# Attention and routed experts on eight cores: expert rows transposed by DMA, three places of x in the second pass, new first and last tiles

## The chip, the cores and the metric

The kernel runs on the eight cores of one Trainium2 chip, each on one of eight sequences. The cores exchange nothing. The metric is the device time of one execution in microseconds, which is that of the slowest core. An interval on a ratio is a 95% interval.

## The reference

For one core x has 4096 rows of 1024 numbers (32 row tiles of 128).

```python
xn = layernorm(x)                       # no weights
Q, K, V = xn @ Wq.T + bq, xn @ Wk.T + bk, xn @ Wv.T + bv
attn = softmax(Q @ K.T / 32) @ V
chosen = argmax(xn @ gate_w.T)          # one of 8 experts for each row
ffn = xn + xn @ expert_w[chosen].T
out = x + attn + ffn
```

## The kernel before

Every engine has its own program, written out by hand, and semaphores order them. The stages are:

- **First pass (V).** SyncE loads a tile of x (`xin`, six places). VectorE takes its mean and variance (`stat`, one tile each for the first four, then pairs; `GROUPS`, `STAT_AFTER`). ScalarE turns them into the factor `rstd` (`small`), GpSimd makes the bias `nmr`, and ScalarE writes the normalized tile `xnb` (`norm`, four places). TensorE transposes it into PSUM (`turn`), ScalarE copies it to `xnT` (`keep`), and TensorE multiplies it by Wv (`vmm`, L982). VectorE adds the bias and keeps V (L572).
- **Folded matrix and queries.** TensorE makes M from Wq and Wk (L1022) and the bias products (`vb`, `cq`), then 64 products that replace Q (L1050); ScalarE evicts them (L893) once `vb` is there. VectorE meanwhile computes three of the seven router differences for each tile of x (`pass1`, L551), and copies `vb` and `cq` out of PSUM after its tenth tile (L602, L604).
- **Attention, steps c from -20 to 262.** In step c TensorE does `pv(c)` (weights times V, 8 matmuls, L1081) and `scores(c + 20)` (32 matmuls of 256 columns, L1066). ScalarE copies the scores from PSUM into `ring` (L945), VectorE takes the running maximum (L640) and subtracts the final one (`sub`, L662), ScalarE takes the exponential (L957), GpSimd sums it (`psum`, L422 to L431). There are two halves of PSUM for scores, so `scores(j)` waits for the maximum of j-2. A block is 16 steps; at its end ScalarE scales two row tiles into `stag` (L934), and GpSimd adds them to the output in HBM by an accumulating DMA (`add_out`, L446).
- **Second pass over x, steps -16 to 88.** VectorE computes the other four router differences (`unit2`, L551), five units in four steps. x comes again by DMA into `px`, which has two places. When the four units of a tile are done ScalarE (`base`) writes the normalized row in bf16 to `xn2` (L875) and x + xn in place (L879); SyncE stores both (L365, L367), waits until the store of the place has landed, and loads the next tile but one into it (L355).
- **Routing, steps 90 to 99** (`route`): ranks by matmul and VectorE, giving the lists `perm` and `widx`.
- **Experts, from step 104.** 39 tiles of rows. The time of each is written in half steps: `half(n)` for the transposes of tile n, two half steps later the first half of the expert product, four half steps later the second (`T_AT`, `H0_AT`, `H1_AT`). GpSimd gathers the rows (`xg`, L460) and two halves of the weights of 1 MB each (`We`, L452), TensorE transposes the rows into `pE` (`turn_xg`, L1090), ScalarE copies them to `xgT` (`evict_x`, L909), TensorE multiplies (L1098), ScalarE evicts (L916), and GpSimd scatters with accumulation into the output (L468). `xg`, `xgT`, `We` and `pE` have one place each.

The job of an even half step 2c stands in TensorE's program between `pv(c)` and `scores(c + 20)`, that of an odd one behind the scores.

## Time and profile before

| | us |
|---|---|
| median of 3 runs | 1543.04 |
| lowest and highest | 1528.17 and 1547.13 |
| the profiled execution | 1537.65 |
| span of its slowest core (core 4) | 1536.0 |
| the other seven cores | 1509.4 to 1520.3 |

The profiled execution took 1.65 us more than the span of its slowest core, and is 5.4 us below the median. The page of the profile is that of core 4. Rows of the profile name the line of the kernel, the engine, the operation and its output and inputs. PE is TensorE, PEld its weight loads, DVE VectorE, ACT ScalarE, POOL GpSimd, SP SyncE; a q behind a name is the engine's queue of DMA issues.

### The profile page before, as it was taken

How to read it: one execution, taken by the hardware profiler on the slowest of the kernel's cores; microseconds unless marked ns; L12 is line 12 of the kernel's file. 1: busy time of each engine (PE TensorE's matmuls, PEld its weight loads, DVE VectorE, ACT ScalarE, POOL GpSimd, SP SyncE). 2: the span in 40 equal slices, each digit the busy share in tenths (PEclk: the TensorE clock that was granted, in tenths of full speed). 3: DMA queues.
4: the chain of work that ended last, by engine and by line, in shares of the span. 5: the costliest groups of instructions: out<-in, count | busy, mean ns of one | idle time of the engine just before them, and what ended most of it. 6: DMA issues, size and time to landing. Idle time of an engine off the chain costs nothing.

```text
span 1536.0 us, 24981 instructions; the slowest of 8 cores (1509.4 to 1536.0 us)
## 1 busy us (share of the span) xinstructions
PE 1400.3 (91%) x9042; PEld 849.8 (55%) x9042; DVE 769.4 (50%) x1111; ACT 608.2 (40%) x772; POOL 568.4 (37%) x523
## 2 busy tenths in 40 slices
PE   4799969999978988978988999999999999999984
PEld 2355444447645655645655666666666666666541
DVE  2687488834766877758866323222323232322400
ACT  3566213334525544544532434343434343434331
POOL 1002000000324444433425454645455555545572
PEclk9899978888989999989999999999999999999997
DMA  9577956623656675766413476767667676757696
GB/s 221 141 167 157 157 154 184 202 96 119 134 146 138 178 153 145 188 147 158 142 49 90 131 200 174 183 167 195 163 197 177 182 194 183 185 159 202 173 230 162
DMA packets 58616, 250.45 MB, mean 163 GB/s; under 512 B 7584, under 2 KB 7968, under 8 KB 47968
## 3 DMA queue, kind: packets, MB, share of 16 engines
q0 software_dynamic: 29056, 152.32, 44.3%
q1 hardware_dynamic: 25408, 81.86, 17.2%
q10 hardware_dynamic: 4032, 14.68, 2.8%
q8 instruction: 74, 1.21, 0.3%
q14 instruction: 46, 0.38, 0.1%
HBM read 202.17 MB, written 87.29 MB: 188 GB/s over the span
## 4 chain that ended last, share of the span: by engine, by line
PE 66%; DMA 13%; DVE 7%; ACT 5%; DVEq 3%; issue 3%; POOL 1%; ACTq 0%; SPq 0%; POOLq 0%
PE pO L1081 20%; PE pS L1066 20%; PE pE L1098 8%; DMA px<-x 8%; PE pO L1050 5%; PE pO L982 5%; DVE dump L551 4%; DMA out<-px 3%; PE pS L1050 2%; PE pS L982 2%; DVEq L639 2%; ACT stag L934 2%; DVE run L640 1%; PE pE L1090 1%; DMA out<-ye,perm 1%
## 5 line engine op out<-in xcount | busy, mean ns | idle before, releaser
L1066 PE MATMUL pS<-Qb,xnT 128*128 128x256 bf16 x4096 | 500.1, 277 | 24.8 <-DVE run L640 23.2
L1081 PE MATMUL pO<-V,ring 128*128 128x512 bf16 x2048 | 497.9, 386 | 6.6 <-ACT stag L934 5.9
L1066 PEld LDWEIGHTS pS<-Qb,xnT 128*128 128x128 bf16 x4096 | 405.8, 99 | 133.3 <-issue 34.4
L640 DVE TENSOR_TENSOR run<-run,pS 128x512 f32<-128x512 f32 x240 | 165.1, 688 | 452.2 <-ACT ring L945 441.1
L945 ACT COPY ring<-pS 128x512 f32<-128x512 f32 x256 | 149.4, 584 | 546.0 <-PE pS L1066 534.3
L1081 PEld LDWEIGHTS pO<-V,ring 128*128 128x128 bf16 x2048 | 200.8, 99 | 221.8 <-issue 27.6
L551 DVE SCALAR_TENSOR_TENSOR dump<-px,nmean,G 128x1024 uint8<-128x1024 f32 x192 | 266.2, 1387 | 81.9 <-DMA px<-x 63.9
L425 POOL TENSOR_TENSOR acc<-acc,ring 128x512 f32<-128x512 f32 x112 | 156.9, 1401 | 264.9 <-ACT ring L957 264.8
L422 POOL TENSOR_TENSOR acc<-ring 128x512 f32<-128x512 bf16 x16 | 20.9, 1306 | 374.0 <-ACT ring L957 374.0
L662 DVE TENSOR_TENSOR ring<-ring,pM 128x1024 f32<-128x1024 f32 x128 | 154.7, 1213 | 4.1 <-issue 2.2
L428 POOL TENSOR_TENSOR acc<-acc,ring 128x512 f32<-128x512 f32 x112 | 149.8, 1338 | 16.1
L957 ACT ACTIVATE ring<-ring,cst_s 128x1024 bf16<-128x1024 f32 x128 | 147.5, 1153 | 20.1 <-DVE ring L662 20.1
L1098 PE MATMUL pE<-We,xgT 128*128 128x512 bf16 x624 | 150.0, 384 | 4.2 <-ACT xgT L909 2.9
L1050 PE MATMUL pO<-xnT,Mt 128*128 128x512 bf16 x352 | 94.5, 437 | 8.5 <-ACT Qb L893 8.5
L452 POOL DMA_INDIRECT We<-s_W,widx x78 | 74.8, 960 | 72.8 <-PE pE L1098 53.7
L1098 PEld LDWEIGHTS pE<-We,xgT 128*128 128x128 bf16 x624 | 61.3, 99 | 65.5 <-issue 8.7
L982 PE MATMUL pO<-Wv,xnT 128*128 128x512 bf16 x352 | 83.4, 389 | 0.0
L916 ACT COPY ye<-pE 128x512 f32<-128x512 f32 x78 | 45.7, 586 | 76.3 <-PE pE L1098 75.1
L1050 PEld LDWEIGHTS pO<-xnT,Mt 128*128 128x128 bf16 x352 | 38.2, 109 | 62.6 <-issue 57.4
L468 POOL DMA_INDIRECT out<-ye,perm x39 | 63.1, 1618 | 20.8 <-issue 11.3
L982 PEld LDWEIGHTS pO<-Wv,xnT 128*128 128x128 bf16 x352 | 34.2, 100 | 38.9 <-issue 3.3
L460 POOL DMA_INDIRECT xg<-s_xnb,perm x39 | 39.6, 1015 | 28.9 <-PE pE L1090 13.7
(126 smaller groups left out, 888.2 us busy)
## 6 DMA issues: line engine op xcount, KB each, us to landing
px<-x SPq DMA_DIRECT2D x64, 512.0 KB, 4.2
xin<-x SPq DMA_DIRECT2D x32, 512.0 KB, 5.2
s_W<-ewp POOLq DMA_DIRECT2D x32, 512.0 KB, 8.4
out<-px SPq DMA_DIRECT2D x32, 512.0 KB, 4.5
out<-stag POOLq DMA_DIRECT2D x32, 512.0 KB
s_xnb<-xn SPq DMA_DIRECT2D x32, 256.0 KB, 4.9
s_Q<-Qst ACTq DMA_DIRECT2D x14, 512.0 KB, 4.6
Qb<-s_Q ACTq DMA_DIRECT2D x14, 512.0 KB, 3.8
```

The costliest lines, as they stand in the source:

```text
L425: g.tensor_tensor(acc[:], acc[:], P0, op=Alu.add).then_inc(p_add, 1)
L428: g.tensor_tensor(acc[:], acc[:], P1, op=Alu.add).then_inc(p_sum, 1)
L551: v.scalar_tensor_tensor(dump[:], xt, nmean[:, i:i + 1], row, op0=Alu.add, op1=Alu.mult, accum_out=out)
L640: v.tensor_tensor(run[:], run[:], ps, op=Alu.max).then_inc(v_max, 1)
L662: v.tensor_tensor(s4, s4, pM[:, 256:512].unsqueeze(1).to_broadcast([128, 4, 256]), op=Alu.subtract).then_inc(v_sub, 1)
L945: a.copy(slot(j), pS[:, (j % 2) * 512:(j % 2 + 1) * 512]).then_inc(a_S, 1)
L957: a.activation(dst, src, Act.Exp, bias=ZERO, scale=1.0 / 32.0).then_inc(a_P, 1)
L982: mm = t.matmul(pX[i % 3][:, h * 512:(h + 1) * 512], xnT4[:, i, dc, :], Wv[:, dc * D + h * 512:dc * D + (h + 1) * 512], start=(dc == 0), s ...
L1050: mm = t.matmul(bank[k % 6], Mt[:, dc * D + j * 128:dc * D + (j + 1) * 128], xnT4[:, 4 * gq:4 * gq + 4, dc, :], start=(dc == 0), stop=(dc ...
L1066: mm = t.matmul(pS[:, o:o + 256], xnT4[:, 2 * k + kt, dc, :], Qb4[:, b % 2, dc, :], start=(dc == 0), stop=(dc == 7))
L1081: mm = t.matmul(pO[q][:, h * 512:(h + 1) * 512], ptile(c, kt, q), V3[:, 2 * k + kt, h * 512:(h + 1) * 512], start=(k + kt == 0), stop=(k = ...
L1098: mm = t.matmul(pE[:], xgT[:, dc * 128:(dc + 1) * 128], We[:, h * 4096 + dc * 512:h * 4096 + (dc + 1) * 512], start=(dc == 0), stop=(dc == 7))
```

## The change

- **Expert rows.** `turn_xg` and `evict_x` are gone. SyncE waits for `xg` and for the second half of the tile before, and issues eight DMAs of 128x128 that transpose from SBUF to SBUF. `expert` waits for all eight, and so does the next gather of rows.
- **Pace.** `half(n)` grows by 29/4 half steps for each tile, 8 before. The last tile stands at half step 484 instead of 513. `LAST` becomes 256.
- **Normalized rows.** They are stored from `xnb` in the first pass, on SyncE's queue; `norm` waits for the store of its place. `xn2` and its ScalarE instruction are gone.
- **Second pass.** `px` has three places. The units begin at step -20. The loads of `G2` go to ScalarE's queue, ahead of the evictions of M.
- **First tiles.** ScalarE makes `nmr` itself for the first four tiles, VectorE copies their transposes to `xnT`, and the statistics of tiles 4 and 5 come before the first eviction of V. The fourth transpose stands between the fourth and fifth chunk of Wv, that of tile 4 behind the product of tile 3.
- **Bias products.** ScalarE copies `vb` and makes `cq`, right behind the evictions of M.
- **End.** The last block isn't scaled into `stag`. SyncE reads its rows back from the output once all scatters have landed, VectorE adds the scaled product (`fin`), and SyncE stores them, one row tile after the other. The accumulating DMAs of the other blocks stand behind a weight gather while experts run.

```diff
-G0 = -16
+G0 = -LEAD
-    return 2 * C0 + 1 + 8 * n
+    return 2 * C0 + 1 + 29 * n // 4
-STAT_AFTER = {2: 4, 3: 5, 4: 6, 5: 7}
+STAT_AFTER = {2: 5, 3: 6, 4: 7}
-    px = at("px", [128, 2 * D], F32, ZB)
-    xn2 = at("xn2", [128, 2 * D], BF16, ZB + 8192)
+    px = at("px", [128, 3 * D], F32, ZB)
+    fin = at("fin", [128, 2 * D], F32, ZB)
...
@@ SyncE
+            def store_xn(i):
+                p = i % 4
+                sy.dma_start(s_xnb[i * 128:(i + 1) * 128, :],
+                             xnb[:, p * D:(p + 1) * D]).then_inc(st_xnb[p], 16)
             for i in range(NT - 6):
                 x_used(i)
                 load_x(i + 6)
+                store_xn(i)
...
             for i in range(NT):
-                p = i % 2
+                p = i % 3
                 sy.wait_ge(a_base, i + 1)
                 sy.dma_start(out_h[i * 128:(i + 1) * 128, :],
                              px[:, p * D:(p + 1) * D]).then_inc(st_base[p], 16)
-                sy.dma_start(s_xnb[i * 128:(i + 1) * 128, :],
-                             xn2[:, p * D:(p + 1) * D]).then_inc(st_xnb[p], 16)
-                if i + 2 < NT:
-                    load_rx(i + 2)
+                if i + 3 < NT:
+                    load_rx(i + 3)
...
+            for n in range(NX):
+                sy.wait_ge(ld_xg, 16 * (n + 1))
+                if n >= 1:
+                    sy.wait_ge(t_H, 2 * n)
+                for dc in range(8):
+                    sy.dma_start(xgT[:, dc * 128:(dc + 1) * 128],
+                                 xg[:, dc * 128:(dc + 1) * 128],
+                                 transpose=True).then_inc(ld_xT, 16)
+            sy.wait_ge(t_H, 2 * NX)
+            for p in range(2):
+                sy.wait_ge(st_y[p], 16 * ((NX + 1 - p) // 2))
+            for q in range(2):
+                sy.dma_start(fin[:, q * D:(q + 1) * D],
+                             out_h[S - 256 + q * 128:S - 128 + q * 128, :]).then_inc(ld_fin, 16)
+            for q in range(2):
+                sy.wait_ge(v_fin, q + 1)
+                sy.dma_start(out_h[S - 256 + q * 128:S - 128 + q * 128, :],
+                             fin[:, q * D:(q + 1) * D]).then_inc(st_fin, 16)
@@ GpSimd
             def gather_x(n):
                 if n >= 1:
-                    g.wait_ge(t_xT, n)
+                    g.wait_ge(ld_xT, 128 * n)
@@ VectorE
             for k in range(4):
                 stat(k)
+            for i in range(4):
+                v.wait_ge(t_tp, i + 1)
+                v.tensor_copy(xnT[:, i * D:(i + 1) * D], (pMb, pEb)[i % 2][:]
+                              ).then_inc(v_xnT, 1)
+            stat(4)
...
-                if i == 9:
-                    v.wait_ge(t_vb, 1)
-                    v.tensor_copy(vb[:], pM[:, 0:9])
-                    v.drain()
-                    v.tensor_scalar(cq[:], pM[:, 16:48], vb[:, 8:9], None,
-                                    op0=Alu.add).then_inc(v_vb, 1)
+            v.wait_ge(a_cq, 1)
...
+            v.wait_ge(ld_fin, 32)
+            for q in range(2):
+                v.wait_ge(t_last, q + 1)
+                v.scalar_tensor_tensor(fin[:, q * D:(q + 1) * D], pO[q][:], linv[:, q:q + 1],
+                                       fin[:, q * D:(q + 1) * D], op0=Alu.mult,
+                                       op1=Alu.add).then_inc(v_fin, 1)
@@ ScalarE
             def norm(i):
...
                 if i >= 4:
                     a.wait_ge(t_tp, i - 3)
+                    a.wait_ge(st_xnb[i % 4], 16 * (i // 4))
...
             def base(i):
-                p = i % 2
                 a.wait_ge(v_rd, i + 1)
-                if i >= 2:
-                    a.wait_ge(st_xnb[p], 16 * (i // 2))
-                xp = px[:, p * D:(p + 1) * D]
-                a.activation(xn2[:, p * D:(p + 1) * D], xp, Act.Identity,
-                             bias=nmr[:, i:i + 1], scale=rstd[:, i:i + 1]
-                             ).then_inc(a_xn2, 1)
-                a.wait_ge(a_xn2, i + 1)
+                xp = px[:, (i % 3) * D:(i % 3 + 1) * D]
                 a.activation(xp, xp, Act.Identity, bias=nmr[:, i:i + 1],
                              scale=rs1[:, i:i + 1]).then_inc(a_base, 1)
-            a.wait_ge(v_vb, 1)
+            a.wait_ge(t_vb, 1)
+            a.copy(vb[:], pM[:, 0:9]).then_inc(a_vb, 1)
+            a.wait_ge(a_vb, 1)
+            a.activation(cq[:], pM[:, 16:48], Act.Identity, bias=vb[:, 8:9],
+                         scale=1.0).then_inc(a_cq, 1)
@@ TensorE
-            def turn_xg(n):
...
             def expert(n, h):
                 t.wait_ge(ld_w[h], 16 * (n + 1))
-                t.wait_ge(a_xT, n + 1) if h == 0 else t.wait_ge(a_y, 2 * n + 1)
+                t.wait_ge(ld_xT, 128 * (n + 1))
+                if n + h:
+                    t.wait_ge(a_y, 2 * n + h)
```

TensorE's program in the expert stage, one tile and the begin of the next. pE<-identb,xg are the transposes, pE<-We,xgT a half of the expert product, pO<-V,ring `pv`, pS<-Qb,xnT `scores`. Before:

```order
L1098 MATMUL pE<-We,xgT 128x512 x8
L1081 MATMUL pO<-V,ring 128x512 x8
L1066 MATMUL pS<-Qb,xnT 128x256 x16
L1081 MATMUL pO<-V,ring 128x512 x8
L1066 MATMUL pS<-Qb,xnT 128x256 x16
L1090 MATMUL pE<-identb,xg 128x128 x8
L1081 MATMUL pO<-V,ring 128x512 x8
L1066 MATMUL pS<-Qb,xnT 128x256 x16
L1098 MATMUL pE<-We,xgT 128x512 x8
```

And of the changed kernel, from the second half of one tile to both halves of the next:

```order
L1142 MATMUL pE<-We,xgT 128x512 x8
L1131 MATMUL pO<-V,ring 128x512 x8
L1106 MATMUL pS<-Qb,xnT 128x256 x16
L1131 MATMUL pO<-V,ring 128x512 x8
L1106 MATMUL pS<-Qb,xnT 128x256 x16
L1131 MATMUL pO<-V,ring 128x512 x8
L1142 MATMUL pE<-We,xgT 128x512 x8
L1106 MATMUL pS<-Qb,xnT 128x256 x16
L1131 MATMUL pO<-V,ring 128x512 x8
L1142 MATMUL pE<-We,xgT 128x512 x8
```

The transposes are gone from TensorE, and from the second half of a tile to the first half of the next there are five pieces of attention, where there were six and the transposes. (At one tile in four it is six pieces.)

SyncE's queue in the second pass, in a row. Before:

```order
L365 DMA out<-px 128x1024
L367 DMA s_xnb<-xn_64 128x1024
L355 DMA px<-x 128x1024
L365 DMA out<-px 128x1024
L367 DMA s_xnb<-xn_64 128x1024
```

And of the changed kernel, with what follows at the end of the pass:

```order
L374 DMA out<-px 128x1024
L362 DMA px<-x 128x1024
L374 DMA out<-px 128x1024 x3
L380 DMA rc_s<-rc 128x288
L381 DMA tri_s<-tri 128x256
L390 DMA_TRANSPOSE xgT<-xg 128x128 x312
```

The store of the normalized rows has moved to the first pass, and 312 transposing DMAs follow the second.

## Rows read from the trace of the kernel before

**Rows 1.** The page's fourth part: the chain that ended last, shares by line.

```profile
PE pO L1081 20%; PE pS L1066 20%; PE pE L1098 8%; DMA px<-x 8%; PE pO L1050 5%; PE pO L982 5%; DVE dump L551 4%; DMA out<-px 3%; PE pS L1050 2%; PE pS L982 2%; DVEq L639 2%; ACT stag L934 2%; DVE run L640 1%; PE pE L1090 1%; DMA out<-ye,perm 1%
```

**Rows 2.** Spans and granted clock of two cores.

```profile
core 1: 1520.3 us, clock 0.962
...
core 4: 1536.0 us, clock 0.942
```

**Rows 3.** Who waited for whom: us in total, times, longest.

```profile
DVE dump L551 <- DMA px<-x: 82.0, 14, 11.9
...
PE pS L1066 <- DVE run L640: 23.2, 14, 5.8
```

**Rows 4.** Stages: length, busy us (instructions) of PE, PEld, DVE, ACT, POOL, clock, DMA share, GB/s.

```profile
45.00:160.00 115.00, 111.45 (x664) 56.42 (x663) 88.23 (x143) 66.84 (x80) 14.54 (x36) 0.98 0.76 166
...
395.00:470.00 75.00, 63.71 (x420) 41.95 (x421) 54.87 (x75) 33.24 (x40) 30.43 (x25) 0.93 0.60 135
...
1024.00:1096.00 72.00, 71.76 (x488) 46.14 (x486) 21.21 (x29) 28.17 (x38) 37.97 (x34) 1.00 0.71 183
...
1460.00:1536.00 76.00, 50.27 (x236) 22.46 (x234) 0.17 (x1) 18.03 (x22) 38.33 (x35) 0.84 0.80 194
```

**Rows 5.** Timeline of the first tiles: start, us, [idle before <- releaser].

```profile
37.88 2.64 DVE L536 BATCH_NORM_STATS2 st<-xin 128x6 f32<-128x512 f32 x4
...
43.89 1.01 PE L973 MATMUL pM<-identb,xnb 128*128 128x128 bf16 x8 [8.83 <-ACT xnb L818]
...
57.01 0.63 PE L973 MATMUL pM<-identb,xnb 128*128 128x128 bf16 x8 [3.54 <-ACT xnb L818]
```

**Rows 6.** Timeline: first wait of the queries (core 4), first maximum (core 1).

```profile
225.06 7.27 PE L1050 MATMUL pO<-xnT,Mt 128*128 128x512 bf16 x26 [8.46 <-ACT Qb L893]
...
331.10 0.69 DVE L637 COPY run<-pS 128x512 f32<-128x512 f32 x1 [8.28 <-ACT ring L945]
```

**Rows 7.** Timeline of ScalarE: the ends of the first and the sixth block.

```profile
463.93 2.12 ACT L934 ACTIVATE stag<-pO,linv 128x1024 f32<-128x1024 f32 x2
...
803.14 2.12 ACT L934 ACTIVATE stag<-pO,linv 128x1024 f32<-128x1024 f32 x2 [1.04 <-DVE linv L779]
```

**Rows 8.** Groups by line: shapes xcount | busy us, mean ns | idle before.

```profile
L551 DVE SCALAR_TENSOR_TENSOR dump<-px,nmean,G 128x1024 uint8<-128x1024 f32 x192 | 266.2, 1387 | 81.9 <-DMA px<-x 63.9 <-issue 3.9
L640 DVE TENSOR_TENSOR run<-run,pS 128x512 f32<-128x512 f32 x240 | 165.1, 688 | 452.2 <-ACT ring L945 441.1 <-issue 4.7
L662 DVE TENSOR_TENSOR ring<-ring,pM 128x1024 f32<-128x1024 f32 x128 | 154.7, 1213 | 4.1 <-issue 2.2 <-PE pM L1142 1.9
...
L1090 PE MATMUL pE<-identb,xg 128*128 128x128 bf16 x312 | 24.6, 224 | 3.8 <-DMA xg<-s_xnb,perm 3.8
```

**Rows 9.** Timeline of TensorE in the expert stage.

```profile
906.37 1.89 PE L1098 MATMUL pE<-We,xgT 128*128 128x512 bf16 x8
908.10 1.89 PE L1081 MATMUL pO<-V,ring 128*128 128x512 bf16 x8
```

**Rows 10.** The page's sixth part and the DMA view: KB each, us to landing.

```profile
px<-x SPq DMA_DIRECT2D x64, 512.0 KB, 4.2
...
out<-px SPq DMA_DIRECT2D x32, 512.0 KB, 4.5
...
s_xnb<-xn SPq DMA_DIRECT2D x32, 256.0 KB, 4.9
...
We<-s_W,widx POOLq DMA_INDIRECT x78, 7.7
...
tri_s<-tri SPq DMA_DIRECT2D x1, 64.0 KB, 2.2
```

**Rows 11.** Timeline of SyncE's queue: start, time to issue.

```profile
780.45 0.56 SPq L375 DMA_DIRECT2D tri_s<-tri  x1
```

**Rows 12.** Timeline of the end: the last matmuls and the last scatter.

```profile
1514.73 3.57 PE L1098 MATMUL pE<-We,xgT 128*128 128x512 bf16 x8 [1.16 <-ACT ye L916]
...
1527.73 1.61 POOL L468 DMA_INDIRECT out<-ye,perm  x1 [9.24 <-DMA out<-stag]
```

More of the change, by code:

```diff
@@ L222, in build_nc @@
         a_xnb = sem("a_xnb")
-        a_xn2 = sem("a_xn2")
-        st_xnb = [sem(f"st_xnb{p}") for p in range(2)]
+        st_xnb = [sem(f"st_xnb{p}") for p in range(4)]
         t_tp = sem("t_tp")
+        v_xnT = sem("v_xnT")
         a_xnT = sem("a_xnT")
@@ L246, in build_nc @@
         v_g2 = sem("v_g2")
-        ld_rx = [sem(f"ld_rx{p}") for p in range(2)]
+        ld_rx = [sem(f"ld_rx{p}") for p in range(3)]
         v_rd = sem("v_rd")
@@ L250, in build_nc @@
         a_base = sem("a_base")
-        st_base = [sem(f"st_base{p}") for p in range(2)]
+        st_base = [sem(f"st_base{p}") for p in range(3)]
         ld_Qb = [sem(f"ld_Qb{p}") for p in range(2)]
@@ L332, in _ @@
                 x_used(i)
+                store_xn(i)
             load_px(0)
@@ L493, in _ @@
                     gather_w(0, 1)
-                    for p in range(2):
-                        g.wait_ge(st_base[p], 16 * 16)
+                    for p in range(3):
+                        g.wait_ge(st_base[p], 16 * ((NT + 2 - p) // 3))
+                if c % 16 == 0 and 16 <= c < NP:
+                    pending.append(c // 16 - 1)
+                due = pending and not C0 <= c <= half(NX - 1) // 2
                 for h in (2 * c - 1, 2 * c):
@@ L828, in keep @@
                 a.copy(xnT[:, i * D:(i + 1) * D], tpb[i % 2][:]).then_inc(a_xnT, 1)
-            small(0)
-            norm(0)
-            small(1)
-            norm(1)
-            keep(0)
-            small(2)
-            norm(2)
-            keep(1)
-            small(3)
-            norm(3)
-            keep(2)
-            keep(3)
+            for i in range(4):
+                small(i)
+                norm(i)
             small(4)
@@ L860, in _ @@
             pX = [pO[0], pO[1], pS]
+            a.wait_ge(v_V, NT)
+            for p in range(4):
+                a.wait_ge(st_xnb[p], 16 * 8)
+            for k in range(3):
+                a.dma_start(G2[:, k * D:(k + 1) * D],
+                            gw_h[:, (4 + k) * D:(5 + k) * D]).then_inc(ld_g2, 16)
             for c in range(8):
@@ L1075, in pv @@
                     t.wait_ge(a_O, 2 * b - 1) if b else t.wait_ge(a_Q, 64)
+                if c == NP - 1:
+                    for q in range(2):
+                        for kt in range(2):
+                            for h in range(2):
+                                mm = t.matmul(pO[q][:, h * 512:(h + 1) * 512],
+                                              ptile(c, kt, q),
+                                              V3[:, 2 * k + kt, h * 512:(h + 1) * 512],
+                                              start=False, stop=(kt == 1))
+                        mm.then_inc(t_last, 1)
+                    return
                 for kt in range(2):
```

110 lines of the change are left out of this document (55 added, 55 removed).

## The prediction, on record before the changed kernel ran

> **What bounds the kernel now.** I read the chain that ended last first: which engine stands at its links, and which links are not TensorE. TensorE's two attention products are 40% of it, the expert product 8%, and the loads and stores of x in the second pass 8% and 3% [rows 1]. So the kernel is TensorE's work, plus places where TensorE waits. Then the stages, for how full TensorE is in each: in the expert stage it is busy 71.76 of 72 us at full clock, in the second pass 63.71 of 75 us, and in the last 76 us only 50.27 at a mean clock of 0.84 [rows 4]. The list of waits gives the reason in the second pass: VectorE waits 82.0 us for x, and TensorE waits for VectorE's maximum (23.2 us in the entries that name it) [rows 3]. Last the cores: core 4 is 1536.0 us with a clock of 0.942, core 1 1520.3 with 0.962 [rows 2]. Core 4 sets the time, so the sum is made on it, and each term must hold on core 1 too.
>
> The unit below is a piece of TensorE's work: `pv`, `scores` or half an expert product, 908.10 - 906.37 = 1.73 us each [rows 9]. A step of attention is two pieces, 3.46 us. A block of 16 steps is 55.4 us, and about 1.3 us more for turning and spreading the maximum; check: with four expert tiles (8 pieces, 13.8 us) and four times the transposes (0.44 us each, estimated from what is left) it makes 72.3, and the stage has about 72.4 [rows 4].
>
> **1. First tiles.** Now TensorE stands idle 8.83 us before the fifth transpose and 3.54 before the seventh, because the statistics of tiles 4 and 5 begin at 37.88, behind three evictions of V [rows 5]. In the changed kernel they come before them. The four copies to `xnT` go to VectorE, which has nothing else there. The two waits are 12.4 us. The first products also begin a little sooner, as far as Wv has landed, and a wait of some 3 us for the first eviction of V remains in their place. Sum: -13 us on TensorE. From below the gain is bounded by DMA: the stage now stores 32 x 256 KB more. `norm` waits for a store of four tiles back, which at about 3.9 us a tile (111.45 us of work for some 29 tiles) leaves over 10 us, against 4.9 us to landing [rows 4, 10]. But the share of DMA is 0.76 at 166 GB/s, and the stores add 0.26 MB every 3.9 us, 67 GB/s, which takes it to about 1.0. I take the whole gain and keep 3 us as its low end.
>
> **2. Queries.** TensorE waits 8.46 us for ScalarE, which waits for VectorE's copy of `vb` behind ten tiles of the first pass [rows 6]. ScalarE now copies it itself in two short instructions while TensorE has six free banks. -8.5 us, and about 1.5 us for the matmuls at half clock behind that wait. What is late next: VectorE. On core 1 it is idle 8.28 us before the first maximum [rows 6]. TensorE gains 13 + 10 = 23 us up to there, VectorE 13 (its first pass moves with the V stage) + 8.3 = 21. So 1 and 2 together give 21 us, between 8 and 23.
>
> **3. Second pass.** Five blocks take 803.14 - 463.93 = 339.2 us, 67.8 each [rows 7], where TensorE has 56.7 to do. The missing 11.1 us are the ring of two places: load 4.2, four units of VectorE, `base`, store 4.5, and only then the next load [rows 10]. A tile lasts 3.2 steps, at most 12 us. With two places the load must be there one tile after the place is done, with three two tiles after, 24 us, against 4 us until `base` is through, 4.5 to 8 of store and 4.2 to 10 of load: 13 to 22. So the wait goes. ScalarE also loses 1.24 us a tile, and SyncE one issue. What is late next is VectorE itself: per block 16 x 0.69, 8 x 1.21, 20 units x (1.39 + about 0.15 for its readout and drain) and some 2.5 us of small ones make 54 us of the 56.7 [rows 8]. With 95% load and work in a fixed order it will hold TensorE up now and then; I take 60 us a block. The price is 7.8 us a block, five blocks, and about as much in steps 0 to 15 and half in the 20 steps before with their earlier start: -50 us. Ends: -25 if VectorE makes it 64 us, -62 at TensorE's floor. Routing keeps its own waits; its constants come sooner: -3.
>
> **4. Expert rows.** TensorE loses 39 x 0.44 = 17 us; its stage is full, so all of it counts [rows 4, 8]. ScalarE's eviction goes, off the path. The pace changes nothing in the sum of TensorE's work. The new wait is the eight transposes. From the end of a tile's second half to the next first half TensorE has five pieces, 8.7 us (six at one tile in four). The trace has no transposing DMA. The nearest from below is a small load of 64 KB on a quiet DMA, 2.2 us to landing, issued in 0.56 us [rows 10, 11]: 7 x 0.56 + 2.2 = 6.1 us. From the store of 256 KB, the same bytes as the eight together, in a loaded stage: 3.9 + 4.9 = 8.8 us. One after the other without overlap it would be 8 x 2.2 = 17.6 us. I take 7 to 8 us, hidden, since the eight are queued together and small. Each us above 8.7 costs 39 us. Behind the waits on SyncE's queue there are only more transposes and the last tile. GpSimd's next gather of rows waits for them too, with sums and weight gathers behind it; but those gathers need the half product that comes later anyway, and the sums are 20 steps ahead. The weights, 7.7 us to landing [rows 10], have seven pieces and half a tile, 13.8 us, instead of 16. The Trainium skill ("Advanced Engine Details and Errata", section X-Bar Transpose (TRN2)) says that on this generation DMA transposes run as fast as ordinary ones; no run so far shows it, and by it 6.1 to 8.8 us would be the whole range.
>
> **5. End.** The experts now stop at step 244, and 12 steps of `pv` alone follow. Before, they ran to the end, with TensorE busy 50.27 of the last 76 us, and that at 0.84 of the clock [rows 4]. The two tiles that still lie behind the last scores have only two or three pieces of cover for their transposes and will wait some 5 us. Net -8 us. Then the tail: last matmul done at 1514.73 + 3.57 = 1518.3, the last scatter issued at 1527.73, end at 1536: 17.7 us [rows 12]. Now: one instruction of VectorE of about 1.3 us, and the second with its store of 4.5 us and the issue, 7.5 us. The read-back waits for the last scatter, about 8 us after step 246, and is covered by nine steps of `pv`. -10 us. The ends of the two together are -5 and -25.
>
> **Sum.** 1536.0 - 21 - 50 - 3 - 17 - 8 - 10 = 1427.0, with 1.65 around the span 1428.7. The median lies 5.4 above the profiled run, 1434; part of that is one core's luck with its clock, so I say 1432.
>
> **The rivals.**
>
> *A. The transposes become the bound (slower).* Place: `expert(n, 0)` waiting for its rows, 39 times. Without overlap, 17.6 us against 8.7 is 8.9 x 39 = 347 us: 1779. It cancels all gains from 8.7 + 111/39 = 11.5 us for the eight, 1.4 us each, and is slower by 2% from 12.5 us on. For it: nothing in the trace proves that such DMAs overlap, and the DMA share there is 0.71 with packets of weights between them [rows 4]. Against: every other DMA of the queue is issued in a third to a half of a us. The slower end has 0.10, the stretch within 2% 0.10.
>
> *B. They are exposed a little.* If one takes 1.3 us, six tenths of the small load's 2.2, the eight take 10.4 us: 1.7 x 39 = 66 us, 1498. Chance 0.12. The Trainium skill's page "VectorE: DVE Perf Modes" (section The three transpose paths) has 1309 ns for one transpose of 128x128 by DMA; no row here shows it, and whether such times add up when eight are queued is the question between this rival and the forecast.
>
> *C. VectorE takes the place of the loads.* Blocks of 64 us, from its load of 95%: 25 us less gained, 1457. Chance 0.14.
>
> *D. The first pass fills the DMA.* 8 MB more in 115 us at a share of 0.76; the gain of 21 us falls to 3: 1450. Chance 0.12.
>
> **How the numbers follow.** The forecast, all waits gone and the transposes hidden, has 0.42. C and D lie within 30 us of it. Faster by over 2% (below 1512, about what a measurement of this kernel can tell from no change) holds the forecast, B, C and D: 0.80. Within 2%: 0.10. Slower: 0.10. The range of 1400 to 1510 takes in B to D and the floors of terms 3 and 5 (12 and 7 us more), and leaves A out.
>
> **What would show it.** In the profile of the changed kernel: no wait over 4 us of TensorE between 35 us and the end of V; none for ScalarE at the first queries; VectorE waiting for x under 15 us in all, blocks of 60 us between the first and the sixth `stag`; expert blocks of 72 us with no wait for `xgT`; under 9 us behind the last matmul. The prediction is wrong if TensorE's waits name the DMA that writes `xgT`, or if the blocks of the second pass stay at 65 us or more with VectorE's maximum as their cause.

## The result, and the profile of the changed kernel

The changed kernel takes 1671.6 us (median of ten runs) against 1530.0 for the kernel before on the same chip: 1.095 times the time, with an interval of 1.092 to 1.098. The forecast was 1432 us, faster; the result lies outside its range of 1400 to 1510. The profiled execution took 1675.6 us on its slowest core; the rows below are of that core, and answer to the groups of rows of before that they name. Some executions of every kernel fall into a second, slower state, in which cores show a lower clock: the ratios leave these out, the medians below do not, and the profiled execution of e3_copies (1585.8 us) is the longest of its four.

All cores are slow alike, with a lower clock than the 0.942 and 0.962 of before [rows 2]:

```profile
core 0: 1674.0 us, clock 0.919
core 1: 1648.6 us, clock 0.927
```

The chain that ended last, by line, answers to [rows 1]. Its first link is no longer TensorE: it is the line of SyncE that issues the transposes, and their landing has 9% more.

```profile
SPq L390 22%; PE pE L1142 12%; PE pO L1131 10%; PE pS L1106 9%; DMA xgT<-xg 9%; PE pO L1090 5%; PE pO L1018 3%; DVE dump L586 3%; DMA out<-px 2%; DMA s_xnb<-xnb 2%; PE pS L1090 2%; PE pS L1018 2%; DVEq L673 2%; DVE run L674 1%; PE pO L1062 1%
```

The list of waits (us in total, times, longest) against [rows 3]. What the second pass waited for has shrunk, x from 82.0 to 28.7 us and the maximum from 23.2 to 4.8. Two new waits of TensorE stand beside it, one of 39 parts and one of a single 19.7 us.

```profile
PE pE L1142 <- DMA xgT<-xg: 194.5, 39, 8.3
POOL xg L492 <- DMA xgT<-xg: 175.7, 30, 11.5
...
DVE dump L586 <- DMA px<-x: 28.7, 4, 22.5
...
PE pO L1062 <- ACT Mt L907: 19.7, 1, 19.7
...
PE pS L1106 <- DVE run L674: 4.8, 7, 2.1
```

The stages (length; busy us and instructions of PE, PEld, DVE, ACT, POOL; clock; DMA share; GB/s) against [rows 4]. The first stage of 40 to 160 us has TensorE busy for 117.86 of 120; a block of the second pass has it busy 57.45 of 58; a block with experts is 103 us long where it was 72, and TensorE is busy for only 78.99 of them, at a clock of 0.88.

```profile
40.00:160.00 120.00, 117.86 (x760) 61.41 (x772) 95.72 (x153) 67.19 (x82) 14.47 (x36) 1.00 1.00 236
...
420.00:478.00 58.00, 57.45 (x396) 39.18 (x401) 51.74 (x72) 26.71 (x33) 28.89 (x25) 1.00 0.85 155
1003.00:1106.00 103.00, 78.99 (x451) 46.60 (x458) 20.26 (x29) 24.26 (x34) 39.67 (x35) 0.88 0.63 149
```

The group of the expert product (busy us, mean ns, idle before) shows two losses in one row: 194.5 us of waiting ahead of it, and a mean of 488 ns for a matmul that took 384 before. Under it, from the view of the tile `xgT`, what SyncE needs to issue one transpose (min, median, max ns).

```profile
L1142 PE MATMUL pE<-We,xgT 128*128 128x512 bf16 x605 | 200.6, 488 | 196.4 <-DMA xgT<-xg 194.5 <-issue 1.3
```

```profile
L390 SPq DMA_TRANSPOSE xgT<-xg x312: 1093/1245/2700, 749.8 to 1637.6; - x156
```

One tile in the timeline (start, us). The second half product runs from 999.69; SyncE issues the eight transposes from 1001.66 for 10.39 us; the next first half product starts at 1014.61, so the whole chain is 12.95 us and the last 2.6 us of it are landing. TensorE had work for 9. It then does its eight matmuls in 3.47 us instead of 1.89: the granted clock is 0.53 over them, behind a wait of 3.96 us. GpSimd, which may gather the next rows only now, has waited 5.46 us.

```profile
999.69 1.89 PE L1142 MATMUL pE<-We,xgT 128*128 128x512 bf16 x8
...
1001.66 10.39 SPq L390 DMA_TRANSPOSE xgT<-xg  x8
...
1014.61 3.47 PE L1142 MATMUL pE<-We,xgT 128*128 128x512 bf16 x8 [3.96 <-DMA xgT<-xg]
...
1015.23 0.99 POOL L492 DMA_INDIRECT xg<-s_xnb,perm  x1 [5.46 <-DMA xgT<-xg]
```

The start, the evictions of M, and the first queries (TensorE and ScalarE). The waits of 8.83 and 3.54 us [rows 5] are now 4.81 and 1.43, and the queries begin without a wait [rows 6]. But at 181.29 ScalarE, which must issue three loads of G first, evicts M after 28.65 us of standing still; what it stood for are the stores of `xnb`, as the second fence says (the view of that scratch tensor: who waited for it, and min, median and max us to landing; 4.9 before as a median [rows 10]). SyncE issued the last of them at 138.6 us, and 41.2 us on from there is 179.8.

```profile
35.06 5.16 PE L1018 MATMUL pO<-Wv,xnT 128*128 128x512 bf16 x16 [4.81 <-DVE V L612]
...
42.55 3.40 PE L1018 MATMUL pO<-Wv,xnT 128*128 128x512 bf16 x15 [1.43 <-ACT xnT L874]
...
179.84 1.35 ACTq L903 DMA_DIRECT2D G<-gwb  x3
181.29 1.93 ACT L907 CAST Mt<-pO 128x1024 bf16<-128x1024 f32 x2 [28.65 <-issue]
...
211.35 9.21 PE L1090 MATMUL pO<-xnT,Mt 128*128 128x512 bf16 x32
```

```profile
  ACT Mt L907: 28.6, 1
...
DMA to landing us min/median/max: 4.9/7.8/41.2
```

The ends of the first and the sixth block against [rows 7]: 292.5 us between them, 58.5 a block, where it was 67.8. Then the end of the kernel against [rows 12]: the last matmul is done at 1666.70 + 1.89 = 1668.6, and the span ends 5.4 us later.

```profile
420.80 2.12 ACT L968 ACTIVATE stag<-pO,linv 128x1024 f32<-128x1024 f32 x2
...
713.29 2.12 ACT L968 ACTIVATE stag<-pO,linv 128x1024 f32<-128x1024 f32 x2 [1.04 <-DVE linv L813]
...
1620.96 3.57 PE L1142 MATMUL pE<-We,xgT 128*128 128x512 bf16 x8 [8.19 <-DMA xgT<-xg]
...
1666.70 1.89 PE L1120 MATMUL pO<-V,ring 128*128 128x512 bf16 x8
1667.84 2.48 DVE L832 SCALAR_TENSOR_TENSOR fin<-pO,linv,fin 128x1024 f32<-128x1024 f32 x2 [2.45 <-PE pO L1120]
1669.52 1.22 SPq L403 DMA_DIRECT2D out<-fin  x2
```

### The profile page after: what moved, and what is told of

The parts are those of the page before. It is cut to its first block, busy times and chain, and to the rows that moved or that the text cites. A ratio compares the mean times of both kernels' runs of the same rounds, so it can differ in the third digit from the quotient of the medians.

```text
span 1674.0 us, 24433 instructions; the slowest of 8 cores (1648.6 to 1674.0 us)
## 1 busy us (share of the span) xinstructions
PE 1403.8 (84%) x8592; PEld 833.9 (50%) x8730; DVE 773.6 (46%) x1115; ACT 530.0 (32%) x701; POOL 566.5 (34%) x517
## 3 DMA queue, kind: packets, MB, share of 16 engines
q0 software_dynamic: 28768, 151.27, 41.2%
## 4 chain that ended last, share of the span: by engine, by line
PE 46%; SPq 22%; DMA 17%; DVE 6%; issue 4%; DVEq 3%; ACT 1%; ACTq 0%; POOL 0%; POOLq 0%
SPq L390 22%; PE pE L1142 12%; PE pO L1131 10%; PE pS L1106 9%; DMA xgT<-xg 9%; PE pO L1090 5%; PE pO L1018 3%; DVE dump L586 3%; DMA out<-px 2%; DMA s_xnb<-xnb 2%; PE pS L1090 2%; PE pS L1018 2%; DVEq L673 2%; DVE run L674 1%; PE pO L1062 1%
## 5 line engine op out<-in xcount | busy, mean ns | idle before, releaser
L1131 PE MATMUL pO<-V,ring 128*128 128x512 bf16 x1938 | 480.0, 387 | 10.0 <-ACT stag L968 3.7
L1142 PE MATMUL pE<-We,xgT 128*128 128x512 bf16 x605 | 200.6, 488 | 196.4 <-DMA xgT<-xg 194.5
L1142 PEld LDWEIGHTS pE<-We,xgT 128*128 128x128 bf16 x624 | 69.2, 115 | 301.8 <-issue 265.8
L1090 PE MATMUL pO<-xnT,Mt 128*128 128x512 bf16 x352 | 79.9, 386 | 0.0
```

The lines of the kernel that those rows point to most:

```text
L1090: mm = t.matmul(bank[k % 6], Mt[:, dc * D + j * 128:dc * D + (j + 1) * 128], xnT4[:, 4 * gq:4 * gq + 4, dc, :], start=(dc == 0), stop=(dc ...
L1131: mm = t.matmul(pO[q][:, h * 512:(h + 1) * 512], ptile(c, kt, q), V3[:, 2 * k + kt, h * 512:(h + 1) * 512], start=(k + kt == 0), stop=(k = ...
L1142: mm = t.matmul(pE[:], xgT[:, dc * 128:(dc + 1) * 128], We[:, h * 4096 + dc * 512:h * 4096 + (dc + 1) * 512], start=(dc == 0), stop=(dc == 7))
```

## The experiments

"Ratio" is to runs of the kernel before on the same chip, which took 1516 to 1530 us (medians); times of different chips are compared through it. "Wait" is TensorE's for the DMA that writes `xgT`, in all and how often; "block" is the mean distance between the ends of the eighth to the thirteenth block. At the pace of before a block holds 4 tiles (also in e5 and e8), in the other kernels 4.4. All but the first two rows are experiments.

| kernel | DMAs a tile, issue of one (ns) | us | ratio | interval | wait | block |
|---|---|---|---|---|---|---|
| before | none | 1530.0 | 1 | | | 72.4 |
| changed | 8 transposes, 1245 | 1671.6 | 1.095 | 1.092–1.098 | 194.5 in 39 | 104.6 |
| e1_te | none | 1429.7 | 0.938 | 0.932–0.945 | | 74.0 |
| e2_te_g2 | none | 1422.9 | 0.934 | 0.927–0.941 | | 74.6 |
| e14_old_end | none | 1426.9 | 0.938 | 0.936–0.940 | | 73.9 |
| e3_copies | 8 copies, 590 | 1566.8 | 1.027 | 1.020–1.035 | 133.2 in 35 | 91.0 |
| e4_four | 4 transposes, 1224 | 1549.5 | 1.020 | 1.013–1.028 | 108.8 in 33 | 87.8 |
| e7_two | 2 transposes, 1234 | 1462.4 | 0.963 | 0.957–0.970 | 43.5 in 15 | 76.4 |
| e9_one_copy | 1 copy, 465 | 1429.3 | 0.941 | 0.934–0.948 | 24.9 in 12 | 74.3 |
| e12_halves | 8 half transposes, 1207 | 1658.9 | 1.090 | 1.080–1.100 | 177.3 in 38 | 100.7 |
| e10_no_weights | 8 transposes, 1234 | 1606.7 | 1.056 | 1.052–1.061 | 142.0 in 39 | 95.4 |
| e13_copies_no_weights | 8 copies | 1432.3 | 0.942 | 0.939–0.944 | 20.3 in 13 | 73.6 |
| e8_window | 8 transposes, 1242 | 1574.6 | 1.036 | 1.030–1.042 | 117.6 in 35 | 82.2 |
| e5_before_dma | 8 transposes, 1234 | 1712.9 | 1.128 | 1.122–1.134 | 169.6 in 38 | 93.4 |

**e1_te: the transposes back on TensorE, all else changed.** SyncE's loop over the tiles is taken out of the changed kernel, and the turning and its eviction by ScalarE come back:

```
-            for n in range(NX):
-                sy.wait_ge(ld_xg, 16 * (n + 1))
...
+            def evict_x(n):
+                a.wait_ge(t_xT, n + 1)
...
+                a.copy(xgT[:], pEb[:]).then_inc(a_xT, 1)
...
+                for dc in range(8):
+                    tr = t.transpose(pEb[:, dc * 128:(dc + 1) * 128],
+                                     xg[:, dc * 128:(dc + 1) * 128], identb[:])
+                tr.then_inc(t_xT, 1)
```

> The changed kernel with one part undone: TensorE transposes the expert rows and ScalarE evicts them, as before; the pace of 29/4 half steps and all else stay. Theory 1 (the eight transposing DMAs are the whole loss: TensorE waits 5 us at each of 39 tiles and runs the next matmuls at half clock): the expert blocks fall from 104 us to 73, and the time to 1435 to 1460 us, ratio 0.94 to 0.95. Theory 2 (the faster pace makes the weights late, or the loads of the first pass cost more than they give): it stays above 1500 us, with waits for We or long blocks.

Theory 1 holds: 1429.7 us, just under its range. The one part costs 0.157 of the time of before (1.095 - 0.938); the rest of the change gains 0.062. In the profile of this kernel a block with experts is TensorE's work from end to end at full clock, and its matmuls take 384 ns again:

```profile
1014.92:1088.41 73.49, 73.49 (x495) 46.93 (x493) 20.51 (x30) 28.79 (x41) 39.67 (x36) 1.00 0.73 190
```

```profile
L1149 PE MATMUL pE<-We,xgT 128*128 128x512 bf16 x624 | 149.8, 384 | 6.1 <-DMA We<-s_W,widx 6.0
```

The two spans differ by 1674.0 - 1429.2 = 244.8 us. Of that the waits for `xgT` are 194.5, and the expert matmuls are busy 200.6 - 149.8 = 50.8 us more, at the lower clock behind those waits. TensorE's own transposes, 23.8 us busy in this kernel, come off. The remaining 23 us are spread over slower attention matmuls and short gaps.

**e2_te_g2: the loads of G behind the evictions of M as well.** On top of e1, these lines of ScalarE leave their place ahead of the evictions of M and stand again, unchanged, just ahead of its wait for `p_rs1`:

```
-            a.wait_ge(v_V, NT)
-            for p in range(4):
-                a.wait_ge(st_xnb[p], 16 * 8)
-            for k in range(3):
-                a.dma_start(G2[:, k * D:(k + 1) * D],
-                            gw_h[:, (4 + k) * D:(5 + k) * D]).then_inc(ld_g2, 16)
```

> As e1_te, and ScalarE issues the three loads of G2, with their waits for the stores of the normalized rows, behind the evictions of M instead of ahead of them. Theory A (the 19.7 us in which TensorE stands idle inside the products of M come from ScalarE waiting there for stores that land 41 us late): 15 to 22 us less than e1_te. Theory B (the stores fill the DMA, and VectorE's first pass is late anyhow, so the wait comes back before the first maximum): under 5 us less.

1422.9 us, 7 us and 0.4% under e1, between what theory A and theory B said, and with intervals that overlap, so the time alone does not show the gain. The wait itself is gone: TensorE's longest for another engine in that stretch is 1.97 us. But another comes back later. TensorE waits 9.1 us at the first maximum, where VectorE now comes last, since its first pass was not moved by the edit. A gap of 19.7 us on TensorE was worth 7 us by the medians, 10 by the spans of the two profiles.

```profile
160.91 3.61 PE L1063 MATMUL pO<-Wk,Wq 128*128 128x512 bf16 x16 [1.97 <-DVE V L605]
```

```profile
PE pS L1107 <- DVE run L664: 9.1, 1, 9.1
```

**e3_copies: plain copies in place of the transposes.**

```
-                                 transpose=True).then_inc(ld_xT, 16)
+                                 ).then_inc(ld_xT, 16)
```

> The changed kernel with eight plain copies of 128x128 in place of the eight transposing DMAs, so the expert rows are not transposed (that part of the computation is wrong); bytes, row lengths of 256 B, waits and queue stay. Theory 1a (the price is the issue of a transposing DMA, 1.25 us each on SyncE's queue): copies take 0.35 to 0.6 us to issue, the eight are there after 6 to 8 us, TensorE doesn't wait, 1415 to 1445 us. Theory 1b (small rows of 256 B queue behind the weights' packets, whatever their kind): TensorE still waits 3 us or more a tile, above 1540 us.

1566.8 us, within theory 1b. A plain copy of 128x128 takes 0.59 us to issue, less than half, and still 133.2 us of waiting are left. Of the waiting a third goes, of the lost time 43% ((1.095 - 1.027) / 0.157). So the issue of a transposing DMA alone is not the cause. In the timeline the second product ends at 1007.6, the eight copies are issued in 5.36 us, until 1013.0, and the next product starts at 1021.84: here 8.8 us are landing (7.0 on the mean of the 35 tiles that wait). Beside them GpSimd's two adds to the output (1004.04) and 1 MB of weights (1008.38) are in flight.

```profile
1004.04 1.96 POOL L478 DMA_DIRECT2D out<-stag  x2
...
1007.67 5.36 SPq L390 DMA_DIRECT2D xgT<-xg  x8
...
1008.38 1.05 POOL L484 DMA_INDIRECT We<-s_W,widx  x1 [2.37 <-PE pE L1142]
...
1021.84 2.47 PE L1142 MATMUL pE<-We,xgT 128*128 128x512 bf16 x8 [3.83 <-DMA xgT<-xg]
```

**e4_four and e7_two: four transposes and two** (2 for 4 in the second).

```
-                for dc in range(8):
+                for dc in range(4):
...
-                    mm = t.matmul(pE[:], xgT[:, dc * 128:(dc + 1) * 128],
+                    mm = t.matmul(pE[:], xgT[:, (dc % 4) * 128:(dc % 4 + 1) * 128],
```

> The changed kernel with four transposing DMAs a tile instead of eight; the expert products read these four chunks twice, so the output of the experts is wrong, and TensorE's work is the same. Theory 1a (issue, 1.25 us each, and 3 us for the last to land): 8 us after the half product, within the 8.7 us of cover, waits under 1 us a tile, 1420 to 1460 us. Theory 1c (a fixed latency of a transposing DMA of some 10 us under load): waits of 3 us or more a tile stay, above 1550 us.

> The changed kernel with two transposes a tile in place of eight; the experts' matmuls read those two chunks four times over, so the expert part of the result is left out (as many matmuls of the same shape stand there). Theory 1 (a fixed row: 1.2 us for each issue and 3 us to land, against the 8.7 us between the second product and the next first one): 2.4 + 3 = 5.5 us, hidden, 1405 to 1440 us. Theory 2 (small rows wait some 9 us behind the gathers of weights however few they are, as the eight plain copies did): 2.4 + 9 = 11.4 us, nearly 3 us exposed in a tile, 1500 to 1550 us, no better than the four.

Four were expected at 1420 to 1460 if only the issue counts and took 1549, close to theory 1c's 1550 and more; two were expected hidden at 1405 to 1440 or at 1500 to 1550, and took 1462, between the two. With 2, 4 and 8 the ratio is 0.963, 1.020 and 1.095: from 4 to 8, where nearly every tile waits, each transpose costs (1.095 - 1.020) x 1522 / 4 / 39 = 0.73 us a tile. That is less than its 1.24 us of issue; with four, six tiles do not wait at all and others for part of it. With two, 2.5 us of issue should have left 6 us and more to land, and still 15 tiles wait: the landing is long in some tiles. With two a tile each still takes 1.23 us to issue, so it is not the queue behind the eight that stretches it.

**e9_one_copy: one copy of 128 rows of 2 KB.**

```
-                for dc in range(8):
-                    sy.dma_start(xgT[:, dc * 128:(dc + 1) * 128],
-                                 xg[:, dc * 128:(dc + 1) * 128],
-                                 transpose=True).then_inc(ld_xT, 16)
+                sy.dma_start(xgT[:], xg[:]).then_inc(ld_xT, 16)
```

> The changed kernel with one plain copy of the gathered tile, 128 rows of 2 KB, in place of the eight transposes: the experts get their rows untransposed, so that part of the result is left out; the chain gather, copy, product and next gather is as it was. Theory 1 (number and small rows of the DMAs make the wait): 0.6 us to issue and 3 to 5 us to land, hidden in 8.7 us, 1405 to 1435 us. Theory 2 (the handover itself, SyncE's two waits and the gather that starts only when the copy has landed, or weights that hold up every other DMA): waits of 2 us or more a tile remain, 1480 us and more.

Theory 1 holds, 1429.3 us. The same 256 KB, the same handover between GpSimd, SyncE and TensorE, and the time is that of e1. So the handover is not the cause; it lies in the number of the DMAs or the size of their rows, which this edit changes together.

```profile
PE pE L1139 <- DMA xgT<-xg: 24.9, 12, 4.8
```

But the copy is not quite hidden: 12 tiles wait 24.9 us for it, as much as TensorE saves by not transposing (23.8 us busy in e1). So even one plain DMA in place of the transposes gains nothing here.

**e12_halves: the same bytes as e4, in eight transposes of 64 rows.**

```
+                for dc in range(4):
+                    for r in range(0, 128, 64):
+                        sy.dma_start(xgT[:, dc * 128 + r:dc * 128 + r + 64],
+                                     xg[r:r + 64, dc * 128:(dc + 1) * 128],
+                                     transpose=True).then_inc(ld_xT, 16)
```

> The changed kernel with eight transposing DMAs a tile of 64 rows each in place of 128: they fill four of the eight chunks, which the experts' matmuls read twice, so the expert part of the result is left out. Bytes and rows are those of the run with four transposes, the number of DMAs is that of the changed kernel. Theory 1 (each transposing DMA costs its 1.2 us of issue whatever its size): 1630 to 1680 us. Theory 2 (the issue goes by the rows, 0.6 us for 64): as with four whole ones, 1535 to 1565 us.

Theory 1 holds: 1658.9 us, ratio 1.090 against 1.020 for four whole ones. The half-size transpose takes 1207 ns to issue, the whole one 1245. The price is by the DMA.

```profile
L391 SPq DMA_TRANSPOSE xgT<-xg x312: 1073/1207/3428, 752.4 to 1611.5; - x156
```

**e10_no_weights and e13_copies_no_weights: without the gathers of weights.** Both load weights for the first tile only, and `expert` waits for these alone:

```
                 if n >= 1:
-                    g.wait_ge(t_H, 2 * (n - 1) + h + 1)
+                    return
```

> The changed kernel without the gathers of the experts' weights after the first tile (all tiles use the first tile's weights, so the expert part of the result is left out); the eight transposes, their places and waits are as they were, and each tile moves 2 MB less. Theory 1 (the chain is the issue on SyncE's queue, 8 by 1.245 us, and some 3 us to land, whatever else the DMA engines move): 1630 to 1675 us. Theory 2 (the transposes' small packets stand in line behind the 2 MB of weights of the tile): the chain falls from 12.9 us to about 11 at once and in the tiles where it took 15 us by more, 2 to 4 us in each of 39 tiles and less half-clock time behind them: 1480 to 1590 us.

> The eight plain 128x128 copies a tile (0.59 us each to issue) in place of the transposes, and the gathers of weights left out after the first tile (both edits together: the expert part of the result is left out). With the weights the copies gave 1.027 times the kernel before; with transposes, leaving the weights out gave back 60 us. Theory 1 (with a short issue, the rest of the copies' chain is their wait behind the weights): 8 by 0.59 and 3 us to land, 7.7 us, hidden in 8.7: 1420 to 1460 us. Theory 2 (256-byte rows take their time by themselves): 1520 us and more.

The pair separates the two causes. Transposes without the weights: 1606.7 us, ratio 1.056 for 1.095, between the two ranges (17 us above theory 2's, 23 below theory 1's). Leaving the weights out returns a quarter of the loss ((1.095 - 1.056) / 0.157). Copies without the weights: 1432.3 us, 0.942, all but 0.004 of the loss gone. So the copies wait behind the weights, the transposes mostly behind each other's issue: 8 x 1.24 = 9.9 us at the medians before the last is issued, with only 9.1 us of cover.

```profile
PE pE L1142 <- DMA xgT<-xg: 142.0, 39, 9.3
```

```profile
PE pE L1142 <- DMA xgT<-xg: 20.3, 13, 4.8
```

The first of these rows is of e10, the second of e13.

The timelines, tile by tile, show the same. Mean us over the tiles that wait: from the end of the second half product to the next first half ("chain"), the issue of the row of DMAs in it, and the time from the end of the last issue to the product. The chain holds 0.1 us more, the start of the issue (0.4 in e8).

| kernel | tiles | chain | issue | after it |
|---|---|---|---|---|
| changed | 38 | 14.2 | 11.1 | 3.0 |
| e10_no_weights | 38 | 12.8 | 10.8 | 1.9 |
| e8_window | 35 | 14.7 | 11.2 | 3.1 |
| e4_four | 33 | 12.3 | 5.4 | 6.8 |
| e3_copies | 35 | 12.8 | 5.7 | 7.0 |
| e13_copies_no_weights | 13 | 9.7 | 5.6 | 4.0 |

With eight transposes the issue fills the chain. With a short issue and the weights in flight the last DMA lands 7 us after its issue, so halving the issue shortens the chain by less than 2 us. That the row's landing is then set by the 1 MB of weights issued beside it is my reading of e3 and e13; for transposes it was not tried (four of them without the weights).

**e8_window: a longer gap.** Seven pieces between the second product and the next first one, instead of five and a quarter:

```
-    return 2 * C0 + 1 + 29 * n // 4
+    return 2 * C0 + 1 + 8 * n
-H1_AT = {half(n) + 4: n for n in range(NX)}
+H1_AT = {half(n) + 3: n for n in range(NX)}
```

> The changed kernel with all its eight transposes, but the second product of a tile one half step earlier (3 behind the start of its tile for 4) and one tile in 8 half steps for 7.25: seven pieces between the second product and the next first one for five and a quarter, 12.1 us for 8.7 to 9. Theory 1 (only the length of the chain against that gap counts, 12.9 us): waits of under 1 us a tile, the last tiles reach some 4 columns past the end of the attention: 1425 to 1480 us. Theory 2 (the rows of 256 bytes take DMA throughput from the weights and the scatters, whatever the gap): the waits stay in another place, 1550 us and more.

1574.6 us, ratio 1.036 for 1.095: some 90 us better than the changed kernel, and 95 above theory 1's range. The number lies in theory 2's range, but the waits stay where they were, for `xgT`. The gap grew by 3.0 us where the attention still runs (2.4 on the mean, as the last tiles stand behind its end), and the mean wait fell only from 194.5 / 39 = 5.0 to 117.6 / 39 = 3.0. The chain over all tiles is 14.2 us on the mean in the changed kernel and 14.6 here. My 12.9 was one tile; the mean is over a microsecond longer, so a gap of 12.1 still leaves waits.

**e5_before_dma: the one part alone, in the kernel before.** The loop on SyncE replaces TensorE's transposes and ScalarE's eviction; nothing else of the change, one tile in eight half steps.

```
+                    sy.dma_start(xgT[:, dc * 128:(dc + 1) * 128],
+                                 xg[:, dc * 128:(dc + 1) * 128],
+                                 transpose=True).then_inc(ld_xT, 16)
```

> The kernel before with one part alone: the expert rows are transposed by eight DMAs a tile on SyncE's queue, all else as it was, its pace of one tile in eight half steps too. Between the second product of a tile and the first of the next lie six pieces of 1.73 us, 10.4 us, where the changed kernel has five and a quarter. Theory 1 (the row of eight, 1.245 us each to issue and some 3 us to land, 12.9 us in all, stands alone between the two products): 2.5 us and more of waiting in each of 39 tiles and matmuls at half the clock behind them, less 17 us of TensorE work: 1590 to 1680 us, 5 to 10% above the kernel before. Theory 2 (the transposes hurt only together with another part of the change, the final adds moved behind the second products or the third place of x): 1500 to 1535 us.

1712.9 us, ratio 1.128, above theory 1's range and far from theory 2's: it needs no other part of the change to lose. It loses somewhat less than in the changed kernel (1.095 / 0.938 = 1.167), as its gap of six pieces, 10.4 us, is longer; the chain is 14.4 us on the mean, nearly that of the changed kernel.

**e14_old_end: the fastest version with the old end.** In e2_te_g2 the last block goes through ScalarE's scaling and GpSimd's accumulating DMAs again; SyncE's read-back and VectorE's two instructions are taken out.

```
-                if c % 16 == 15 and 0 <= c < NP - 1:
+                if c % 16 == 15 and 0 <= c < NP:
...
-                if c % 16 == 0 and 16 <= c < NP:
+                if c % 16 == 0 and 16 <= c <= NP:
```

> The fastest version so far (TensorE transposes in the changed kernel, the seven G2 loads behind the evictions of M), with the end of the kernel before: the last block's rows are scaled by ScalarE and added by GpSimd's accumulating DMAs; nothing is read back. Theory 1 (the read-back saves what the profiles show behind the last matmul, 17.7 us before and 5.5 us after): 1430 to 1440 us, about 12 us over the 1423 of that version. Theory 2 (the end overlaps the last tile's scatter anyway): within 4 us of it.

1426.9 us, ratio 0.938, against 0.934 with the read-back: not the 12 us of theory 1. The 4 us are at the edge of theory 2's and the intervals overlap, so the time doesn't show a difference. The profiles do show one behind the last matmul. In this kernel the last matmul is done at 1411.25 + 1.89 = 1413.1 of a span of 1425.4, 12.3 us; with the read-back (second fence, e2_te_g2) at 1411.89 + 1.89 = 1413.8 of 1418.8, 5.0 us.

```profile
1411.25 1.89 PE L1103 MATMUL pO<-V,ring 128*128 128x512 bf16 x8
1413.30 2.12 ACT L951 ACTIVATE stag<-pO,linv 128x1024 f32<-128x1024 f32 x2 [15.80 <-PE pO L1103]
1415.01 1.89 POOL L460 DMA_DIRECT2D out<-stag  x2 [7.71 <-ACT stag L951]
```

```profile
1411.89 1.89 PE L1121 MATMUL pO<-V,ring 128*128 128x512 bf16 x8
1413.03 2.48 DVE L825 SCALAR_TENSOR_TENSOR fin<-pO,linv,fin 128x1024 f32<-128x1024 f32 x2 [2.45 <-PE pO L1121]
1414.39 1.55 SPq L396 DMA_DIRECT2D out<-fin  x2
```

So of the 17.7 us of before, 7 go with the read-back. The other 5 are gone with either end; I put them down to the last tiles, which no longer end beside the last block, and no run shows that by itself. The version to keep is e2_te_g2: 0.934 times the kernel before, interval 0.927 to 0.941.

## Why the prediction was wrong, step by step

**Step 4, expert rows, is the step that failed.** It took the eight transposes at 7 to 8 us, hidden in 8.7, with bounds of 6.1 and 8.8 from the issue of an ordinary load (0.56 us [rows 11]) and a store of the same bytes [rows 10]. Measured: 1.245 us to issue each as a median, 11.1 us for the eight on the mean, 12.95 us until they had landed in one tile and 14.2 on the mean. Two things were mis-set. The issue of a transposing DMA was priced like that of a plain one, which is right for plain ones (590 ns in e3) and half of what a transposing one takes, whatever its rows (1207 ns for 64 of them in e12). And the landing was priced with a quiet queue's 2.2 us, or as one DMA of the same bytes: one DMA is indeed nearly hidden (24.9 us of waiting in e9), but eight with rows of 256 bytes are not while weights are in flight (133.2 us in e3, 20.3 without the weights in e13).

Rivals A and B between them had the mechanism: B that each takes 1.3 us and they add up, A that TensorE then waits at every tile. B's 10.4 us and 1498 left out the landing behind the last issue. Rival B's page, "VectorE: DVE Perf Modes" of the Trainium skill (section The three transpose paths), has 1309 ns for one transpose; here SyncE needs 1245 ns for the issue of each, and they add up. The sentence that I let bound the range, from the Trainium skill's page "Advanced Engine Details and Errata" (section X-Bar Transpose (TRN2)), that such DMAs are as fast as ordinary ones, does not hold for this shape: with eight plain copies in their place the time is 1567 us, with transposes 1672. Of the copies' own loss, the Trainium skill's page "DMA: Bandwidth & Descriptors" (section Specifications) has 512 bytes as the smallest transfer that reaches full rate; eight copies with 256-byte rows at 1567 us and one with rows of 2 KB at 1429 agree, though the number of DMAs changes with it. The small rows alone do not cost it: without the weights the same eight copies took 1432.

Rival A's rule was too cheap even where it was right. It priced each us above 8.7 at 39 us and put the point of no gain at 11.5 us and of 2% slower at 12.5 (12.3, if both times are medians). With 14.2 us it gives 1427 + 5.5 x 39 = 1642, and the span was 1674. What it left out are the matmuls behind each wait, at half the clock: 50.8 us in the expert product alone. Its chance of 0.20 for "not faster" was too low for an operation that the trace did not show and whose cover was one microsecond thick.

**Step 1, first tiles, was right in its size.** The waits of 8.83 and 3.54 us became 4.81 and 1.43, "some 3 us" for the first eviction of V being 4.8, and the first products begin 5 us sooner. TensorE starts on M 12.7 us earlier, for 13 forecast (the first row is of before):

```profile
165.15 7.07 PE L1022 MATMUL pO<-Wk,Wq 128*128 128x512 bf16 x32
...
152.46 6.85 PE L1062 MATMUL pO<-Wk,Wq 128*128 128x512 bf16 x31
```

Rival D did not come in this stage: DMA is full there (share 1.00 at 236 GB/s, as worked out), and TensorE is still busy 117.86 of 120 us. What the stores cost came one stage later, in step 2.

**Step 2, queries, was right for its own place and missed a wait that the change added.** The first queries start without waiting. But the loads of G, moved from SyncE's queue to ScalarE's, bring the waits for the stores of `xnb` ahead of the evictions of M, and TensorE stands 19.7 us. I had listed those stores only as load on the DMA engines in step 1, not as something that an engine waits for with others queued behind it. So steps 1 and 2 together gave only a few us of their 21, less than the 8 that I had as their low end: the scores begin at 324.0 us on core 0 and at 315 to 325 over the eight cores, and on six of the eight cores of before they began at 324 to 326. On core 4, on which I made the sum, they began at 347.1, for the granted clock was 0.81 in its queries and 1.00 on core 1 (before, cores 1 and 4):

```profile
240.00:300.00 60.00, 60.00 (x280) 27.18 (x278) 53.23 (x84) 23.99 (x35) 0.00 (x0) 1.00 0.76 223
...
240.00:300.00 60.00, 60.00 (x230) 24.85 (x229) 53.44 (x83) 19.25 (x28) 0.00 (x0) 0.81 0.69 207
```

Moving the loads behind the evictions (e2) removed the wait; the time fell by 7 us, and the scores begin at 301 to 312 us on the eight cores.

**Step 3, second pass, was right in kind and too small.** The forecast was 60 us a block against measured 58.5 (56.8 to 59.1 in the first four, 62.8 in the fifth). VectorE's waits for x are 28.7 us instead of under 15, but 22.5 of them are one wait before the first pass begins, beside the loads of that stage. From the first scores to the first expert product it is 504.7 us before and 438.2 here, 66.5 less for the 53 forecast with the routing. Rival C did not come: TensorE waits 4.8 us for the maximum.

**Step 5, end, was right in the tail and wrong in the tiles.** 5.4 us lie behind the last matmul, 7.5 were said. The last two tiles wait 8.2 and 8.3 us where some 5 were said, for the reason of step 4.

With the transposes left on TensorE the other steps had been forecast at 21 + 50 + 3 + 8 + 10 = 92 us. By the medians of one chip they gave 1521.3 - 1429.7 = 91.6 us in e1, and 98.4 in e2; by the spans it is 106.8 and 117.2, with the slow clock of core 4 in both. That 92 fits 91.6 is luck: in e1, with the stall, steps 1 and 2 gave a few us of 21, and the stretches behind them gave that much more.

## What to carry to other kernels

When a helper is moved from a full engine to a DMA queue, set its whole latency (the issue of one, times their number, plus the landing) against the gap between its input and its consumer. Where the trace has no instruction of that kind, time one first, or leave cover well above the guess. Here 0.6 us of TensorE's work per tile was given away for a 14 us chain in a 9 us gap. And a load that moves to another engine's queue takes its waits along: list what is queued behind them.

## What the runs showed of the hardware

- A transposing DMA of 128x128 bf16 within SBUF takes SyncE 1.24 us to issue, a plain one of the same shape 0.59, one of 128 rows of 2 KB 0.465, and a transposing one of 64 rows 1.207.
- Eight plain DMAs of 256-byte rows landed 7.0 us after the last was issued with weights in flight, on the mean of the 35 tiles that waited (8.8 in the tile shown); without the weights (e13) TensorE waited for them 20.3 us in the whole kernel instead of 133.2.
- Behind a wait of 3.96 us eight expert matmuls took 3.47 us instead of 1.89, at a granted clock of 0.53. Over 39 tiles the product's extra time is 50.8 us, 1.3 a tile on top of a mean wait of 5.0.
- Stores of 256 KB in a stage with the DMA engines at a share of 1.00 took 7.8 us to land as a median and 41.2 at most, for a median of 4.9 in the kernel before.
